# Graph attention with residual LayerNorm: moving masks, normalisation and additions between ScalarE, VectorE and GpSimd

## The diff under test

GpSimd makes the row-major mask of block 1 of each step from step 2 on, and normalises all steps but the last; ScalarE did both. VectorE makes two additions of a step (3 and 6) in place of one (5). Of a step's 32 score tiles, 21 instead of 19 have their mask written into the bank ahead: 1 by VectorE (5 before) and 20 by ScalarE (14 before). Nine of ScalarE's (EARLY) are written three tiles ahead, right behind the exponential that has read the same bank, the others two tiles ahead. The positions in TABLE change, and `masks_made` becomes one semaphore for each of the four blocks.

```diff
--- before.py
+++ after.py
@@ -19,30 +19,36 @@
 
 
 TABLE = [
-    (0, ("cols", 1, 1)), (1, ("max", 1, 1, 0)), (2, ("cols", 1, 0)), (2, ("fill", "k", 1)), (2, ("mask", 1, 2)),
-    (2, ("max", 1, 1, 1)), (2, ("values", 6)), (3, ("max", 1, 1, 2)), (3, ("fill", "q", 1)), (4, ("add", 1)),
-    (4, ("fill", "k", 3)), (4, ("max", 1, 1, 3)), (5, ("values", 7)), (5, ("cols", 1, 2)), (5, ("mask", 1, 3)),
-    (6, ("max", 1, 2, 0)), (7, ("fill", "q", 0)), (7, ("q",)), (7, ("copy", "q")), (7, ("denoms",)), (7, ("drain",)),
-    (7, ("add", 2)), (8, ("low", "q")), (8, ("turn", "denoms")), (9, ("recip",)), (10, ("fill", "k", 0)),
-    (10, ("max", 1, 2, 1)), (10, ("divide",)), (10, ("fill", "q", 3)), (11, ("fill", "q", 2)), (11, ("values", 0)),
-    (11, ("max", 1, 2, 2)), (13, ("max", 1, 2, 3)), (15, ("max", 1, 3, 0)), (15, ("add", 3)), (16, ("max", 1, 3, 1)),
-    (17, ("values", 1)), (17, ("mask", 2, 0)), (18, ("max", 1, 3, 2)), (18, ("max", 1, 3, 3)), (20, ("norm", 2)),
-    (20, ("shift",)), (20, ("fill", "k", 2)), (20, ("values", 2)), (20, ("values", 3)), (21, ("max", 2, 0, 0)),
-    (22, ("project",)), (24, ("add", 5)), (25, ("v",)), (25, ("k",)), (25, ("cols", 1, 3)), (25, ("shift_row",)),
-    (25, ("mask", 2, 1)), (25, ("copy", "v")), (25, ("max", 2, 0, 1)), (25, ("add", 6)), (25, ("copy", "k")),
-    (26, ("add", 7)), (27, ("low", "k")), (28, ("stats",)), (28, ("values", 4)), (28, ("values", 5)),
-    (29, ("max", 2, 0, 2)), (31, ("pow",)), (31, ("max", 2, 0, 3)),
+    (0, ("fill", "q", 2)), (0, ("fill", "k", 2)), (0, ("cols", 1, 0)), (1, ("mask", 1, 2)), (2, ("max", 1, 1, 0)),
+    (2, ("add", 1)), (3, ("fill", "q", 1)), (3, ("cols", 1, 1)), (4, ("values", 6)), (4, ("fill", "k", 0)),
+    (4, ("values", 7)), (5, ("max", 1, 1, 1)), (5, ("cols", 1, 2)), (7, ("max", 1, 1, 2)), (8, ("drain",)),
+    (8, ("fill", "q", 0)), (10, ("mask", 1, 3)), (10, ("max", 1, 1, 3)), (10, ("denoms",)), (10, ("turn", "denoms")),
+    (11, ("max", 1, 2, 0)), (13, ("max", 1, 2, 1)), (13, ("values", 0)), (13, ("fill", "k", 1)), (13, ("recip",)),
+    (14, ("max", 1, 2, 2)), (14, ("divide",)), (15, ("max", 1, 2, 3)), (16, ("mask", 2, 0)), (16, ("values", 1)),
+    (17, ("fill", "q", 3)), (17, ("max", 1, 3, 0)), (19, ("max", 1, 3, 1)), (19, ("fill", "k", 3)),
+    (20, ("max", 1, 3, 2)), (20, ("values", 2)), (21, ("add", 2)), (21, ("max", 1, 3, 3)), (22, ("shift",)),
+    (22, ("cols", 1, 3)), (23, ("q",)), (23, ("k",)), (23, ("copy", "q")), (23, ("v",)), (23, ("shift_row",)),
+    (23, ("add", 3)), (23, ("low", "q")), (23, ("copy", "k")), (24, ("values", 3)), (24, ("copy", "v")),
+    (25, ("low", "k")), (25, ("project",)), (25, ("norm", 2)), (25, ("mask", 2, 1)), (27, ("max", 2, 0, 0)),
+    (27, ("values", 4)), (28, ("max", 2, 0, 1)), (28, ("values", 5)), (28, ("stats",)), (29, ("max", 2, 0, 2)),
+    (30, ("add", 5)), (31, ("add", 6)), (31, ("add", 7)), (31, ("max", 2, 0, 3)), (31, ("pow",)),
 ]
 
 
 
-BY_VECTOR = (5, 8, 20, 22, 23)
-
-
-VECTOR_ADDS = (5,)
-
-
-BY_SCALAR = (3, 4, 6, 7, 9, 12, 13, 17, 18, 19, 21, 26, 29, 30)
+BY_VECTOR = (11,)
+
+
+VECTOR_ADDS = (3, 6)
+
+
+BY_SCALAR = (5, 6, 7, 12, 13, 14, 15, 16, 17, 21, 22, 23, 24, 25, 26, 27, 28, 29, 30, 31)
+
+
+EARLY = (7, 13, 16, 17, 23, 26, 27, 28, 31)
+
+
+GPSIMD_MASKS = (1,)
 
 
 def build_kernel(nc, x, x_cols, adj, wq, wk, wv, wo_t, bo, out):
@@ -233,7 +239,7 @@
         sums_added = [sem(f"sums_added{i}") for i in range(2)]
         fills = sem("fills")
         consts = sem("consts")
-        masks_made = sem("masks_made")
+        masks_made = [sem(f"masks_made{c}") for c in range(NB)]
         job_full = [sem(f"job_full{i}") for i in range(2)]
         job_free = [sem(f"job_free{i}") for i in range(2)]
         scores_ready = sem("scores_ready")
@@ -275,6 +281,18 @@
                 eng.wait_ge(first_k_loaded[h], 16 * STACK_DMAS // 2)
             eng.wait_ge(stacks_loaded[h], 16 * (STACK_DMAS * b + STACK_DMAS // 2))
 
+        def by_gpsimd(s, item):
+
+            return item[2] in GPSIMD_MASKS and s >= 0
+
+        def mask_free(eng, to, c):
+            eng.wait_ge(adj_loaded[c % 2], 32 * to + 16 * (c // 2 + 1))
+            if to >= 1:
+
+                eng.wait_ge(cols_turned[c], 16 * to)
+                m = max(max_job[to - 1, c, h] for h in range(H))
+                eng.wait_ge(job_free[m % 2], uses(m) + 1)
+
         def cols_full(eng, s):
             for c in range(NB):
                 eng.wait_ge(cols_turned[c], 16 * (s + 1))
@@ -334,15 +352,15 @@
 
                     to, c = s + item[1], item[2]
                     if to + (c + 2) // NB < STEPS and (to > 0 or c >= 2):
-                        sp.wait_ge(masks_made, NB * to + c + 1)
+                        sp.wait_ge(masks_made[c], to + 1)
                         sp.dma_start(adj_in[:, c % 2, :], adj_blocks[NB * to + c + 2]).then_inc(adj_loaded[c % 2], 16)
                 if item[0] == "more_adj":
                     for c in range(2):
-                        sp.wait_ge(masks_made, c + 1)
+                        sp.wait_ge(masks_made[c], 1)
                         sp.dma_start(adj_in[:, c, :], adj_blocks[c + 2]).then_inc(adj_loaded[c], 16)
                 if item[0] == "cols":
                     to, c = s + item[1], item[2]
-                    sp.wait_ge(masks_made, NB * to + c + 1)
+                    sp.wait_ge(masks_made[c], to + 1)
                     if to >= 2:
 
                         sp.wait_ge(scores_ready, (to - 1) * TILES)
@@ -385,6 +403,20 @@
                     fill_stack(pool, s, *item[1:])
                 if item[0] == "add" and s < LAST and item[1] not in VECTOR_ADDS:
                     add_group(pool, nc.gpsimd, s, item[1])
+                if item[0] == "mask" and by_gpsimd(s, item):
+                    to, c = s + item[1], item[2]
+                    pool.wait_ge(consts, 4)
+                    mask_free(pool, to, c)
+                    nc.gpsimd.tensor_scalar(mask[:, c, :], adj_in[:, c % 2, :], 0, MASKED, ALU.is_le, ALU.mult
+                                            ).then_inc(masks_made[c], 1)
+                if item[0] == "norm" and s - item[1] < LAST:
+                    to = s - item[1]
+                    pool.wait_ge(offset_ready, to + 1)
+                    if to >= 2:
+                        pool.wait_ge(stored[to % 2], 16 * (to // 2))
+                    for c in range(NB):
+                        nc.gpsimd.tensor_scalar(y_norm[:, to % 2, c, :], y[:, c, :], rstd[:, c:c + 1], offset[:, c:c + 1],
+                                                ALU.mult, ALU.add).then_inc(norm_ready, 1)
                 if item == ("divide",):
                     pool.wait_ge(recips_ready, s)
                     pool.wait_ge(drained, s)
@@ -525,14 +557,15 @@
                         act.wait_ge(sums_added[g // SUMMED], before * ADDS + max(g % SUMMED, 1))
                     nc.scalar.activation(probs[:, (t // H) % RING, t % H, :], scores[(s * TILES + t) % 3][:], ACT.Exp,
                                          scale=SCALE).then_inc(probs_ready, 1)
-                    if t + 2 in BY_SCALAR:
-
-                        if t + 2 == min(BY_SCALAR):
-                            cols_full(act, s)
-                        if s * TILES + t > 0:
-                            act.wait_ge(probs_ready, s * TILES + t)
-                        nc.scalar.mul(scores[(s * TILES + t + 2) % 3][:], mask_cols[:, s % 2, (t + 2) // H, :], -1.0
-                                      ).then_inc(seeded_by_act, 1)
+                    for u in (t + 2, t + 3):
+                        if u in BY_SCALAR and (u in EARLY) == (u == t + 3):
+
+                            if u == min(BY_SCALAR):
+                                cols_full(act, s)
+                            if s * TILES + u > 2:
+                                act.wait_ge(probs_ready, s * TILES + u - 2)
+                            nc.scalar.mul(scores[(s * TILES + u) % 3][:], mask_cols[:, s % 2, u // H, :], -1.0
+                                          ).then_inc(seeded_by_act, 1)
                 if kind == "drain":
                     act.wait_ge(values_done, s * MT)
                     act.wait_ge(concat_ready, s - 1)
@@ -553,27 +586,21 @@
                         for h in range(H if b else 0):
                             stacks_full(act, b - 1, h)
                         nc.scalar.copy((q_hi if what == "q" else k_hi)[:], job[slot][:]).then_inc(hi_ready, 1)
-                if kind == "mask":
+                if kind == "mask" and not by_gpsimd(s, item):
                     to, c = s + item[1], item[2]
-                    act.wait_ge(adj_loaded[c % 2], 32 * to + 16 * (c // 2 + 1))
                     act.wait_ge(fills, FILLS)
-                    if to >= 1:
-
-                        act.wait_ge(cols_turned[c], 16 * to)
-                        m = max(max_job[to - 1, c, h] for h in range(H))
-                        act.wait_ge(job_free[m % 2], uses(m) + 1)
+                    mask_free(act, to, c)
```

(13 more changed lines are left out.)

## The computation

```python
Q = jnp.einsum('bnd,hde->bhne', x, Wq)
K = jnp.einsum('bnd,hde->bhne', x, Wk)
V = jnp.einsum('bnd,hde->bhne', x, Wv)
scores = jnp.einsum('bhne,bhme->bhnm', Q, K) / sqrt(32)
scores = jnp.where(adj[:, None] > 0, scores, -jnp.inf)
attn = jax.nn.softmax(scores, axis=-1)
heads = jnp.einsum('bhnm,bhme->bhne', attn, V)
concat = heads.transpose(0, 2, 1, 3).reshape(8, 1024, 128)
y = x + concat @ Wo.T + bo
out = (y - mean(y)) / sqrt(var(y) + 1e-5)      # over the last axis
```

## Where the time went without the edit

| | before |
|---|---|
| median of 3 runs | 583.31 us (583.18 to 583.92) |
| profiled execution, its time | 582.45 us |
| profiled execution, span | 580.6 us |
| PE busy | 543.4 us, 94% |
| ACT busy | 501.4 us, 86% |
| DVE busy | 482.3 us, 83% |
| POOL busy | 402.2 us, 69% |
| mean granted TensorE clock | 0.962 |
| addition of probabilities on POOL, x75 | 4.59 us each |
| addition of probabilities on DVE, x17 | 2.29 us each |
| bank written by DVE, x80 | 0.69 us each |

### One profiled run, no edit

One profiled execution on the slowest core, in us unless ns is written; L12 is line 12 of the kernel. 1 busy time (PEld: TensorE's weight loads), 2 busy tenths in 40 slices (PEclk: granted clock), 3 DMA queues, 4 the chain that ended last, 5 costly groups with the idle time before them and its releaser, 6 DMA issues.

```text
span 580.6 us, 9615 instructions
## 1 busy us (share of the span) xinstructions
PE 543.4 (94%) x2840; PEld 266.7 (46%) x2840; DVE 482.3 (83%) x862; ACT 501.4 (86%) x919; POOL 402.2 (69%) x159
## 2 busy tenths in 40 slices
PE   5397899999999999999999999999999999999883
PEld 2234454545545454545545454545445454444231
DVE  1396878999989888989989888999989888988374
ACT  3034899999999999999999999999999999998892
POOL 5400566789777867789787867789787868788622
PEclk9556999999999999999999999999999999999997
DMA  3995787278916986489915986388915975432011
GB/s 141 216 257 138 181 212 150 61 205 228 218 53 153 245 218 135 79 207 226 218 60 149 234 230 131 84 208 224 213 63 147 249 190 121 126 59 56 1 36 37
DMA packets 111490, 89.43 MB, mean 154 GB/s; under 512 B 75984, under 2 KB 93008, under 8 KB 111440
## 3 DMA queue, kind: packets, MB, share of 16 engines
q1 hardware_dynamic: 110576, 87.13, 61.3%
q0 software_dynamic: 576, 1.57, 1.2%
q10 hardware_dynamic: 288, 0.13, 0.1%
HBM read 42.40 MB, written 4.46 MB: 81 GB/s over the span
## 4 chain that ended last, share of the span: by engine, by line
PE 87%; issue 3%; DMA 2%; DVE 2%; POOL 2%; ACT 2%; SPq 1%; ACTq 0%; POOLq 0%; DVEq 0%
PE scores L437 23%; PE job L462 21%; PE heads_acc L447 20%; PE scores L436 8%; PE job L491 5%; PE job L468 5%; PE job L503 2%; PE job L475 2%; POOL prob_sums L310 2%; DMA q_stack<-q_hi 1%; SPq L296 1%; DMA wk_sb<-wk 1%; DVE prob_sums L310 1%; DVE q_lo L623 0%; ACT y_norm L577 0%
## 5 line engine op out<-in xcount | busy, mean ns | idle before, releaser
L608 DVE CUSTOM_DVE_ANT_0 masked_scores<-job,mask 128x1024 bf16<-128x1024 f32 x256 | 304.6, 1219 | 35.0 <-PE job L462 34.0
L310 POOL TENSOR_TENSOR prob_sums<-prob_sums,probs 128x2048 f32<-128x2048 f32 x60 | 275.2, 4587 | 66.6 <-ACT probs L526 59.5
L526 ACT ACTIVATE probs<-scores 128x512 f32<-128x512 f32 x512 | 287.6, 603 | 37.4 <-PE scores L437 31.2
L437 PE MATMUL scores<-q_stack,k_stack 97*128 97x512 f32 x512 | 233.6, 502 | 5.6 <-ACT scores L534 4.9
L462 PE MATMUL job<-k_stack,q_stack 96*128 96x512 f32 x512 | 174.8, 431 | 12.3 <-DMA k_stack<-k_lo 5.8
L437 PEld LDWEIGHTS scores<-q_stack,k_stack 97*128 97x128 f32 x512 | 98.6, 194 | 103.1 <-ACT probs L526 67.7
L534 ACT ACTIVATE scores<-mask_cols 128x512 f32<-128x512 bf16 x224 | 138.4, 618 | 0.0
L447 PE MATMUL heads_acc<-probs,values 128*32 128x512 f32 x1024 | 129.8, 601 | 0.0
L462 PEld LDWEIGHTS job<-k_stack,q_stack 96*128 96x128 f32 x512 | 98.6, 201 | 54.0 <-issue 25.0
L310 POOL TENSOR_TENSOR prob_sums<-probs 128x2048 f32<-128x2048 f32 x15 | 68.9, 4594 | 75.8 <-ACT probs L526 43.4
L565 ACT ACTIVATE mask<-adj_in,masked 128x1024 bf16<-128x1024 int32 x64 | 74.0, 1157 | 25.7 <-DMA adj_in<-adj 19.1
(11 more groups left out here) (47 smaller groups left out, 269.0 us busy)
## 6 DMA issues: line engine op xcount, KB each, us to landing
adj_in<-adj SPq DMA_DIRECT2D x64, 512.0 KB, 3.8
q_stack<-q_hi SPq DMA_DIRECT2D x64, 128.0 KB, 3.5
k_stack<-k_hi SPq DMA_DIRECT2D x56, 128.0 KB, 2.8
x_t<-x_cols SPq DMA_DIRECT2D x8, 512.0 KB, 4.6
q_stack<-q_lo SPq DMA_DIRECT2D x32, 128.0 KB, 3.5
x_res<-x SPq DMA_DIRECT2D x16, 256.0 KB, 4.0
out<-y_norm SPq DMA_DIRECT2D x16, 256.0 KB, 2.4
k_stack<-k_lo SPq DMA_DIRECT2D x28, 128.0 KB, 2.8
```

Source lines behind the costliest of these rows:

```text
L310: ops.tensor_tensor(prob_sums[:, i].rearrange("p h n -> p (h n)"), before.rearrange("p h n -> p (h n)"), probs[:, g % RING].rearrange("p h ...
L437: nc.tensor.matmul(bank[:], k_stack[par][:, h, mt * P:mt * P + P], q_stack[par][:, half, h, :], start=False, stop=True, skip_group_check=t ...
L526: nc.scalar.activation(probs[:, (t // H) % RING, t % H, :], scores[(s * TILES + t) % 3][:], ACT.Exp, scale=SCALE).then_inc(probs_ready, 1)
L608: nc.vector.tensor_tensor_reduce(out=masked_scores[:, slot, :], in0=job[slot][:], in1=mask[:, c, :], scale=1.0, scalar=LOWEST, op0=ALU.sub ...
```

## Measured

Run time went up by 1.3%.

| | before | after |
|---|---|---|
| median, runs beside each other | 583.24 us (4 runs, 582.39 to 583.92) | 591.06 us (4 runs, 589.9 to 591.68) |
| ratio | 1 | 1.0134, 95% interval 1.0109 to 1.0159 |
| span of the profiled execution | 580.6 us | 588.9 us |

The account below looks back on a forecast made before the run. The prediction took ScalarE and TensorE to share the limit; with ScalarE level, 0.46 us less TensorE work and two long ScalarE blocks gone gave 0.3 us in about 15 steps, 4.5 us off 583.3: 579 us, between 570 and 591.

Parts of the forecast that it names:

- neither VectorE nor GpSimd bounds a step: VectorE gets 0.45 us less a step; GpSimd swaps a 4.59 us addition for 3 to 4 us; neither sets step length.
- The size of GpSimd's new work: On GpSimd, the gained mask and four normalisations were put at 3 to 4 us, against a lost 4.59 us addition.
- The rival that the prediction named: On ScalarE, nine early writes each wait 0.15 us or more, 1.4 us a step, giving 590 us; slower had chance 0.42.
- the other side: The outcome slower by over 0.2%, chance 0.42; its strongest way, ScalarE's early writes waiting, gives 590 us.
- ScalarE stays level: ScalarE's load per step: six more bank writes add 2.7 us; one mask and four normalisations fewer take off 2.8 us.
- The gain of 0.3 us a step: In about 15 steps, fewer TensorE mask matmuls and two long ScalarE blocks gone save 0.3 us each, 4.5 us in all.
- the two mask matmuls: TensorE loses two mask matmuls a step, estimated at 0.23 us each, 0.46 us a step.

## Looking back

### Why the prediction was wrong

It forecast 579 us, faster, with a range up to 591; the kernel takes 591.06 us, 1.3% slower.

**Main cause.** The prediction set the addition that GpSimd loses against the mask and the normalisations that it gains, and said that neither VectorE nor GpSimd bounds a step. That is the step that failed: GpSimd's order bounded seven of the fifteen steps. The change moves addition 5 from VectorE to GpSimd and puts the normalisation and the new mask ahead of it, behind the addition that needs the denominators, and the first exponential of the next step can't start before addition 5 has read its ring slot. From the denominators on GpSimd worked for 22.4 us without a gap (4.59 + 1.27 + 4.58 + 1.74 + 5.64 + 4.59, which overlap by a few hundredths), and the denominators come 10.1 us into the step: 32.6 us, the time that the even steps 2 to 12 and step 13 all took, where before they took 31.7 to 32.1 and 30.6. Those seven steps hold 6.9 us of the 8.3 us by which the span grew. With nothing changed but the mask's place on GpSimd, behind addition 5, the kernel took 585.11 us, 1.0060 of before in place of 1.0134, and its span fell from 588.9 to 582.6 us.

**The size of GpSimd's new work.** The prediction put mask and normalisations at 3 to 4 us a step. They took 5.64 + 1.74 = 7.4 us. Of this 5.4 us are their own, 3.64 and 1.74, and 2.0 us are a collision that the sum didn't have: the mask starts 0.04 to 0.14 us behind an addition of 2.25 us on VectorE, which the change also moved there, and ends later by what is left of it. In the one step where the mask came 0.20 us ahead of VectorE's addition it took 3.64 us, and GpSimd's chain ended 3.55 us ahead of the next step. At 3 to 4 us the chain would have ended 3.4 to 4.4 us sooner, and without the collision alone 2.0 us sooner; the largest delay seen at the end of a step is 2.0 us. By this reckoning, which no run tested, either would have held nothing up: order and collision together made the delay. Nor did a run put addition 5 back on VectorE. The Trainium skill, "GPSIMD Engine Reference", section 4.1, calls one-input elementwise work on GpSimd roughly line-rate and two-input work about twice as slow as on VectorE. For the additions this trace agrees, 4.59 us against 2.29. For the mask it doesn't: one input of 1,024 elements took 3.64 us at best, 3.6 ns an element, and the two-input addition 2.2 ns.

**The rival that the prediction named.** It let nine early bank writes wait 0.15 us or more each for the exponential ahead, 1.4 us a step. The wait exists (a write starts 0.63 us behind such an exponential, by the median, in place of 0.48), but only for 3 of the 9, since the others follow another write, and it isn't what made the kernel slow: with all writes two tiles ahead it took 647.82 us. The prediction's figure for the other side, 590 us, came near by luck: the time was lost by another mechanism.

**ScalarE stays level.** It doesn't quite. The prediction set six writes (2.7 us) against the mask and the normalisations (2.8 us). With GpSimd's mask moved, where steps are again as long as before, ScalarE was busy 31.44 us of a step of 31.8 in place of 30.71 (step 10), and 32.53 us of a step of 33.4 in place of 31.62 (step 11): 0.7 to 0.9 us more. A write adds 0.52 us by the medians of the distances between starts (0.48 + 0.52, less 0.48 for an exponential behind another), not 0.45, and the three waits add 0.45 us a step. That isn't what the seven steps were held by: moving GpSimd's mask shortened them with ScalarE's work unchanged.

**The gain of 0.3 us a step.** It didn't come. With GpSimd's chain out of the way most steps took what they took before, 31.8 and 33.4 us. The removal of the mask from ScalarE is worth something: with it back on ScalarE the kernel took 591.64 us, 6.5 more than with it on GpSimd behind addition 5. What uses that up and the two mask matmuls is not settled. One candidate is ScalarE's fuller load: with the mask moved it is idle about 0.4 us in most even steps, 1.1 us before, and 0.35 us in each step when it makes the mask. Another is that the new order has one more run of product matmuls a step, which by the chain costs 0.32 us; but joining two runs made the kernel slower, 595.5 us, since ScalarE ran out of scores for 1.19 us behind the longer run.

**What is open.** With the mask moved the kernel is still 0.6% above before; its trace has this in step 13 (31.2 against 30.6 us), step 14 (30.4 against 29.7) and in the exponentials of step 15 (29.3 against 27.8). No run isolated those.

### What to carry to other kernels

Before work goes to an engine with idle time, draw that engine's order from the event that releases it to the item that others wait for, and add up the durations: an engine busy 70% of the time can hold a step when the new item stands ahead of the one that frees a buffer. Then look at what VectorE does while GpSimd's new item runs: here which of the two started first, by 0.2 us, decided 2 us. Steps of different work that all take the same time are the sign of such a chain. Put the new item behind the one that frees the buffer, and keep early bank writes or long matmul runs as they are until a run shows that the exchange between TensorE and ScalarE bears the change.

### What the runs showed of the hardware

- A GpSimd instruction that started while VectorE was in an addition of two SBUF tensors ended later by what was left of that addition, less about 0.15 us: the mask 5.61 to 5.72 us in place of 3.64 with 2.11 to 2.23 us left (11 of 14 masks), an addition 6.25 us in place of 4.59 with 1.80 left, and in the kernel before, where GpSimd had no normalisation, its last division 3.24 us in place of 1.28 with 2.09 left. With the order turned round, the mask 0.20 us ahead, the mask took 3.64 us and VectorE's addition 2.98 in place of 2.25. What the two engines share there no run shows.
- Four normalisations of 128x128 took GpSimd 1.74 us, against 1.67 us on ScalarE. The Trainium skill, "Perfetto Trace Analysis", section "GPSIMD Engine Instruction", advises to time GpSimd by the distance between starts and to hold a recorded span for unreliable. In this trace the two differ little: the mask starts 1.82 us behind the first of the four.
- The first full-width matmul behind a run of the 32-column product matmuls took 0.43 us in place of 0.24. The Trainium skill, "TensorEngine Tiling (Array Packing)", section "Key Properties", says that a change of tiling mode drains TensorE; the 0.19 us agree with that, as far as a trace with modelled ends can show it.
- A bank written two tiles ahead in place of three, at 9 of 32 tiles, took the kernel from 591 to 648 us.
